# Raw-row logits in groups of four tiles, low weight parts through PSUM, and gathered rows normalised one tile ahead

**Profiler page.** The page is one execution under the profiler, slowest core; times in us unless marked ns, Lnnn a source line. Parts: engine busy times, 40 slices in busy tenths (PEclk is TensorE's granted clock), DMA queues, the critical chain, the costliest instruction groups (busy, mean ns, idle before and its releaser), DMA issues.

```text
span 1477.7 us, 30176 instructions
## 1 busy us (share of the span) xinstructions
PE 1252.8 (85%) x8674; PEld 1037.2 (70%) x8675; DVE 919.7 (62%) x2305; ACT 723.7 (49%) x1864; POOL 751.8 (51%) x614
## 2 busy tenths in 40 slices
PE   2819999999368999999999999999865549999997
PEld 2817888888346767677676777777645438888886
DVE  6483444444348787777777787877757554444443
ACT  3423333433246666666666666666623333333332
POOL 7705677776124343434343434344428416777775
PEclk9999999999679999999999999999995559999999
DMA  8543444444463416060432406051016434444444
GB/s 286 183 125 59 72 75 77 72 74 67 129 152 83 105 43 144 1 165 18 123 61 72 112 24 160 0 148 24 1 57 187 130 123 66 72 75 75 74 72 58
DMA packets 95364, 134.71 MB, mean 91 GB/s; under 512 B 17296, under 2 KB 61072, under 8 KB 95312
## 3 DMA queue, kind: packets, MB, share of 16 engines
q1 hardware_dynamic: 62912, 78.95, 20.7%
q0 software_dynamic: 27264, 37.82, 15.9%
q10 hardware_dynamic: 5136, 17.30, 3.8%
HBM read 72.16 MB, written 61.88 MB: 91 GB/s over the span
## 4 chain that ended last, share of the span: by engine, by line
PE 64%; DVE 16%; ACT 7%; issue 6%; DMA 3%; POOL 2%; POOLq 0%; SPq 0%; ACTq 0%; DVEq 0%; PEldq 0%
PE psum L73 14%; PE psum L75 12%; PE psum L74 12%; PE psum L1327 6%; ACT p_rows L1131 5%; DVE negmax L1222 5%; PE psum L677 4%; PE psum L1339 4%; PE psum L1266 3%; PE psum L604 3%; PE psum L671 2%; PE psum L597 2%; DVE p_rows L1155 2%; PE psum L1274 2%; DVE xf L577 1%
## 5 line engine op out<-in xcount | busy, mean ns | idle before, releaser
L1155 POOL TENSOR_SCALAR p_rows<-p_rows,factor 128x128 f32<-128x128 f32 (+3 forms) x256 | 273.4, 1086 | 412.6 <-DVE factor L1231 412.6
L1131 ACT ACTIVATE p_rows<-psum,negmax 128x512 f32<-128x512 f32 (+3 forms) x512 | 263.3, 534 | 126.1 <-DVE negmax L1222 126.1
L1222 DVE TENSOR_REDUCE negmax<-psum 128x1 f32<-128x512 f32 (+3 forms) x512 | 209.4, 481 | 51.3 <-PE psum L1274 51.3
L701 ACT ACTIVATE h<-psum 128x512 f32<-128x512 f32 x142 | 84.8, 597 | 317.8 <-PE psum L75 317.8
L727 DVE TENSOR_TENSOR xt_lo<-psum,xt_hi 128x256 fp32r<-128x256 f32 x142 | 60.3, 425 | 253.1 <-ACT xt_hi L705 249.8
L415 POOL DMA_INDIRECT xg<-moe_xf,ids x142 | 140.2, 987 | 123.0 <-DVE ids L583 68.9
L1327 PE MATMUL psum<-ident,p_rows 128*128 128x128 f32 x1280 | 165.7, 278 | 26.0 <-ACT p_rows L1131 22.9
L1327 PEld LDWEIGHTS psum<-ident,p_rows 128*128 128x128 f32 x1280 | 146.7, 142 | 42.8 <-ACT p_rows L1131 22.4
L73 PE MATMUL psum<-w_hi,ht_lo 128*128 x568 | 170.8, 301 | 0.2
L74 PE MATMUL psum<-w_lo,ht_hi 128*128 x568 | 158.9, 280 | 0.0
L75 PE MATMUL psum<-w_hi,ht_hi 128*128 x568 | 158.7, 279 | 0.0
(11 more groups left out here) (168 smaller groups left out, 2812.9 us busy)
## 6 DMA issues: line engine op xcount, KB each, us to landing
staged<-in_w ACTq DMA_DIRECT2D x32, 512.0 KB, 3.9
q_rows<-q_rows_d SPq DMA_DIRECT2D x64, 192.0 KB, 5.1
k_rows<-k_rows_d SPq DMA_DIRECT2D x64, 192.0 KB, 5.6
q_rows_d<-xn_or_qk SPq DMA_DIRECT2D x45, 256.0 KB
moe_xf<-xf SPq DMA_DIRECT2D x16, 512.0 KB, 4.4
k_rows_d<-qk_hi SPq DMA_DIRECT2D x30, 256.0 KB
x_rows<-in_x SPq DMA_DIRECT2D x4, 1024.0 KB, 14.0
x_after_first<-x_rows SPq DMA_DIRECT2D x4, 1024.0 KB, 8.8
```

Of the source, the lines that this page charges most:

```text
L1131: last = act.activation(m.rows_of(h)[:, IN_ROWS[i]:IN_ROWS[i] + (i + 1) * P], s[:, AT_QUERY[i]:AT_QUERY[i] + (i + 1) * P], ACT.Exp, bias=m ...
L1155: last = eng.tensor_scalar(m.rows_of(h)[:, cut], m.rows_of(h)[:, cut], m.factor[h % 2][:, i:i + 1], None, ALU.mult)
L1222: dve.tensor_reduce(m.negmax[:, i, h % GH:h % GH + 1], s[:, AT_QUERY[i]:AT_QUERY[i] + (i + 1) * P], AX.X, ALU.max, negate=True).then_inc(s ...
```

**Starting point.**

| What | us |
|---|---|
| median of three runs | 1481.81 |
| the profiled execution, its span | 1479.56, 1477.7 |
| first expert stage: statistics of the first quarter of the rows start | 11.14 |
| logits leave PSUM | 66.97 |
| first gather is issued | 106.78 |
| second expert stage: statistics start | 1100.90 |
| logits leave PSUM | 1163.69 |
| first gather is issued | 1203.43 |

**Computes.**

```python
def _L0_ffn_ref(x, ln_gamma, ln_beta, gate_w, w1, w2):   # x is _layernorm(x) already
    xf = x.reshape(-1, Cc)
    mu = jnp.mean(xf, axis=-1, keepdims=True)
    var = jnp.var(xf, axis=-1, keepdims=True)
    rn = (xf - mu) * jax.lax.rsqrt(var + EPS) * ln_gamma + ln_beta
    logits = rn @ gate_w.T                               # 8 experts
    probs = jax.nn.softmax(logits, axis=-1)
    rw, sel = jax.lax.top_k(probs, 2)
    comb = jnp.sum(jax.nn.one_hot(sel, E) * rw[..., None], axis=1)
    h = jax.nn.gelu(jnp.einsum('nc,efc->enf', xf, w1), approximate=False)
    y = jnp.einsum('enf,ecf->enc', h, w2)
    return jnp.einsum('enc,ne->nc', y, comb).reshape(B, T, Cc)
x = x + 0.5 * _L0_ffn_ref(_layernorm(x), ...)
x = x + _L0_attn_ref(_layernorm(x), ...)
x = x + 0.5 * _L0_ffn_ref(_layernorm(x), ...)
```

**Change tried.** The logits are taken from raw rows: 8 groups of 4 tiles are transposed to PSUM, copied out by ScalarE as two 128x512 pieces, multiplied with the gate as the stationary operand (four tiles to four groups of 32 PSUM partitions), copied by VectorE and transposed back. Mean, both scale factors and beta enter afterwards. Raw rows go to HBM as soon as they are there, with mean and scale factor in two more columns, and VectorE normalises each gathered tile in place, two tiles ahead of its hidden product. The rows that the results are added to are stored before the routing instead of after it. GpSimd makes the low parts of 7 chunks only; the other 9 are formed in PSUM by TensorE (identity times chunk, minus identity times high part), and ScalarE copies them out. The exponential stands behind chunk 9 in ScalarE's list. Six gather buffers take the place of three.

```diff
-XG = 3
-XF = 2
+XG = 6
+GT = 4
+GROUPS = NT // GT
+GE = 32
...
+    BY_POOL = 7
+    EARLY = (2, 3, 4, 5)
+    GROUPS_AT = {1: (0, 1), 2: (2, 3), 3: (4, 5), 5: (6, 7)}
+    EXP_AT = 9
+    BEFORE_RANKS = 4
...
# sync: stores
+        for q, cut in enumerate(quarters):
+            sp.wait_ge(c.x_rows[q], 16)
+            sp.dma_start(rows[:, cut, 0:C], c.x[:, cut, :]).then_inc(self.rows_stored, 16)
+        for cut in quarters:
+            sp.dma_start(there[:, cut, :], c.x[:, cut, :]).then_inc(self.sum_started, 16)
         sp.wait_ge(self.comb_ready, 1)
...
# act_split
+        def leave_psum(g):
+            if g >= 2:
+                act.wait_ge(self.scored, g - 1)
+            for k in range(KC):
+                act.wait_ge(self.x_in_psum, KC * g + k + 1)
+                act.activation(m.xt4[g % 2][:, k, :], self.c.bank[2 * (g % 2) + k], ACT.Copy).then_inc(self.xt_ready, 1)
...
         for n in range(2 * self.NCH):
             act.wait_ge(self.staged_in[n % STAGED], 16 * (n // STAGED + 1))
             act.activation(w[0][:, c * self.CH:(c + 1) * self.CH], m.staged[n % STAGED][:], ACT.Copy)\
                .then_inc(self.hi_done, 1)
+            if n + STAGED - 1 < 2 * self.NCH:
+                if n > self.BY_POOL:
+                    act.wait_ge(self.lo_in_psum, n - self.BY_POOL)
+                elif n:
+                    act.wait_ge(self.lo_done, n)
+                load(n + STAGED - 1)
+            if n > self.BY_POOL:
+                low_part(n - 1)
+            for g in self.GROUPS_AT.get(n, ()):
+                leave_psum(g)
+            if n == self.EXP_AT:
+                act.wait_ge(self.shifted, 1)
+                act.activation(m.ex[:], m.logits[:], ACT.Exp).then_inc(self.ex_ready, 1)
+        low_part(2 * self.NCH - 1)
...
# tensor
+        def low_part(n):
+            i = n - self.BY_POOL
+            pe.wait_ge(self.hi_done, n + 1)
+            if i >= 2:
+                pe.wait_ge(self.lo_left, i - 1)
+            for half in range(2):
+                nc.tensor.matmul(there, c.ident[:], m.staged[n % STAGED][:, cut], start=True, stop=False)
+                last = nc.tensor.matmul(there, m.minus[:], w[0][:, ...], start=False, stop=True)
+            last.then_inc(self.lo_in_psum, 1)
+        for g in range(GROUPS + 3):
+            if g < GROUPS:
+                turn(g)
+            if 1 <= g <= GROUPS:
+                score(g - 1)
+            if g >= 3:
+                by_token(g - 3)
+        pe.wait_ge(self.by_token, GROUPS)
         pe.sem_inc(self.logits_done, 1)
+        for n in range(self.BY_POOL, self.BY_POOL + self.BEFORE_RANKS):
+            low_part(n)
         pe.wait_ge(self.chosen_ready, 1)
         ...
+        for n in range(self.BY_POOL + self.BEFORE_RANKS, 2 * self.NCH):
+            low_part(n)
+        pe.wait_ge(self.lo_left, 2 * self.NCH - self.BY_POOL)
         acc = bank[3][:, 0:NS]
...
# dve_tiles
+        def normalise(n, r):
+            x = m.xg[r % XG]
+            dve.wait_ge(self.gathered[r % XG], 16 * (ROUND // XG * n + r // XG + 1))
+            dve.tensor_scalar(x[:, 0:C], x[:, 0:C], x[:, C + E:C + E + 1], x[:, C + E + 1:XW], ALU.subtract, ALU.mult)\
+               .then_inc(self.xg_ready, 1)
...
+            if not isinstance(j, int) or j + 2 < NS:
+                normalise(n, r + 2)
```

More of the change, by code:

```diff
@@ L33 @@
 NEG = -3.0e38
-XW = C + E
+XW = C + E + 2
 SPARE = N
@@ L99, in __init__ @@
         self.bank = [psum[:, i, :] for i in range(8)]
+        self.pairs = [psum[:, 2 * i:2 * i + 2, :].rearrange("p a b -> p (a b)") for i in range(2)]
+        self.both = psum[:, 6:8, :].rearrange("p a b -> p (a b)")
         self.sets = [psum[:, 3 * i:3 * i + 3, :].rearrange("p a b -> p (a b)") for i in range(2)]
@@ L111, in __init__ @@
         self.gw = sb("gw", [P, KC, E], F32)
-        self.gw_gamma = sb("gw_gamma", [P, KC, E], F32)
+        self.gw_gamma = sb("gw_gamma", [P, KC, GE], F32)
+        self.ones_f = sb("ones_f", [P, P], F32)
         self.at_zero = sb("at_zero", [P, NT], F32)
@@ L122, in __init__ @@
         self.waited = sem("waited")
-    CONSTS = 12
+    CONSTS = 14
     def sync(self, sp):
@@ L141, in pool @@
         c.did(pool.memset(self.zeros[:], 0.0))
+        c.did(pool.memset(self.ones_f[:], 1.0))
+        c.did(pool.memset(self.gw_gamma[:], 0.0))
         c.did(pool.memset(self.fresh[:], 1.0))
@@ L165, in vector @@
         for k in range(KC):
-            dve.tensor_scalar(self.gw_gamma[:, k, :], self.gw[:, k, :], self.gamma[:, k:k + 1], None, ALU.mult)\
+            dve.tensor_scalar(self.gw_gamma[:, k, 0:E], self.gw[:, k, :], self.gamma[:, k:k + 1], None, ALU.mult)\
                .then_inc(self.beta_ready, 1)
@@ L199, in __init__ @@
             self.rstd2 = sb("rstd2", [P, NT], F32)
-            self.xf = [sb(f"xf{i}", [P, 4, C], F32) for i in range(XF)]
-            self.xt4 = [sb(f"xt4_{i}", [P, KC * P], F32) for i in range(4)]
+            shared = [sb(f"xt_or_hot{i}", [P, KC * GT * P], F32) for i in range(HOT)]
+            self.xt4 = [x[:].rearrange("p (k n) -> p k n", k=KC) for x in shared]
+            self.by_expert = [sb(f"by_expert{i}", [P, 2 * P], F32) for i in range(2)]
+            self.minus = sb("minus_ident", [P, P], F32R)
+            self.fixed = sb("fixed", [P, 2, E], F32)
+            self.extra = sb("extra", [P, NT, E + 2], F32)
             self.logits = sb("logits", te, F32)
@@ L226, in __init__ @@
             self.wsel = sb("wsel", [P, NS], F32)
-            free = [x[:].rearrange("p a b -> p (a b)").bitcast(F16) for x in self.xf]
+            free = [x[:].bitcast(F16) for x in shared]
             n = HOT_T * TOPK
@@ L248 @@
     NCH = E * WE // CH
-    EARLY = (3, 4, 5, 6)
-    BEFORE_X = 6
+    BY_POOL = 7
[3 more added lines that the diff above has]
+    BEFORE_RANKS = 4
     def __init__(self, core, mem, tag, sums):
@@ L265, in __init__ @@
         self.hi_done = sem("hi_done")
+        self.minus_ready = sem("minus_ready")
+        self.lo_in_psum = sem("lo_in_psum")
+        self.lo_left = sem("lo_left")
         self.lo_done = sem("lo_done")
@@ L269, in __init__ @@
         self.rstd_ready = sem("rstd_ready")
[L270 to L273, removed]
+        self.var2_ready = sem("var2_ready")
+        self.rstd2_ready = sem("rstd2_ready")
+        self.rows_stored = sem("rows_stored")
+        self.fixed_done = sem("fixed_done")
+        self.fixed_ready = sem("fixed_ready")
+        self.x_in_psum = sem("x_in_psum")
+        self.xt_ready = sem("xt_ready")
         self.scored = sem("scored")
+        self.by_expert_ready = sem("by_expert_ready")
+        self.by_token = sem("by_token")
         self.logits_done = sem("logits_done")
@@ L286, in __init__ @@
         self.landed_counted = sem("landed_counted")
+        self.xg_ready = sem("xg_ready")
         self.gathered = [sem(f"gathered{i}") for i in range(XG)]
@@ L313, in sync @@
         rows = self.xf_d[0:N, :].rearrange("(t p) c -> p t c", p=P)
-        for g in range(NT // 4):
-            sp.wait_ge(self.xf_ready, 4 * (g + 1))
-            sp.dma_start(rows[:, 4 * g:4 * g + 4, 0:C], self.m.xf[g % XF][:]).then_inc(self.xf_stored[g % XF], 16)
-        sp.wait_ge(self.comb_ready, 1)
[L318 to L322, removed]
+        there = self.sums[0][0:N, :].rearrange("(t p) c -> p t c", p=P)
+        quarters = [slice(q * NT // c.QUARTERS, (q + 1) * NT // c.QUARTERS) for q in range(c.QUARTERS)]
+        for q, cut in enumerate(quarters):
[3 more added lines that the diff above has]
+            sp.dma_start(there[:, cut, :], c.x[:, cut, :]).then_inc(self.sum_started, 16)
+        sp.wait_ge(self.comb_ready, 1)
+        sp.dma_start(rows[:, :, C:XW], self.m.extra[:]).then_inc(self.comb_stored, 16)
         for sum_d in self.sums[1:]:
@@ L338, in load @@
                .then_inc(self.staged_in[n % STAGED], 16)
[L340 to L346, removed]
+        def leave_psum(g):
[5 more added lines that the diff above has]
+        def low_part(n):
+            w, c = (m.w1, n) if n < self.NCH else (m.w2, n - self.NCH)
+            i = n - self.BY_POOL
+            act.wait_ge(self.lo_in_psum, i + 1)
+            act.activation(w[1][:, c * self.CH:(c + 1) * self.CH], self.c.pairs[i % 2], ACT.Copy).then_inc(self.lo_left, 1)
         for n in range(STAGED - 1):
@@ L350, in act_split @@
         for n in range(2 * self.NCH):
[L351 to L357, removed]
             w, c = (m.w1, n) if n < self.NCH else (m.w2, n - self.NCH)
@@ L361, in act_split @@
                .then_inc(self.hi_done, 1)
+            if n + STAGED - 1 < 2 * self.NCH:
[12 more added lines that the diff above has]
+        low_part(2 * self.NCH - 1)
     def scalar(self, act):
         self.act_split(act)
-        act.wait_ge(self.shifted, 1)
-        act.activation(self.m.ex[:], self.m.logits[:], ACT.Exp).then_inc(self.ex_ready, 1)
         m = self.m
@@ L388, in low_parts, with again @@
                     .then_inc(self.lo_done, 1)
+        def again(q):
```

(105 more changed lines are left out.)

**Effect.** Run time went up by 1.9%.

The changed kernel takes 1507.2 us, the median of four runs (1506.16 to 1511.05), against 1480.78 us for the kernel before beside it. The ratio is 1.019, with a 95% interval of 1.0157 to 1.0224. The profiled execution has a span of 1504.4 us, 26.7 us more than before.

What follows compares the result with a forecast made beforehand. The prediction took a serial route to the row numbers to bound each prologue and TensorE to bound the loops. Its sum was 1481.8 less two times 13 us, 1456 us, with a range of 1436 to 1474.

Steps and rivals of the forecast that it cites:

- the loops' term: Both expert loops: bound by TensorE as before, normalising in VectorE's idle time, buffers nearly nothing; no time added to the sum.
- the logits would leave PSUM near 41 us: First prologue, scoring: turning raw rows some 17 us earlier, with fewer scoring steps, brings the logits near 41 us.
- the exponential, behind chunk 9 on ScalarE: First prologue: exponential at 55 to 59 us instead of 70.2, a gain of 11 to 15 us.
- the 35 us behind it: First prologue: the stretch from the exponential to the row numbers, claimed to stay at 35 us.
- The loads: Prologue: loads of 3.9 us each share the queues with 8.4 MB of stores that were later before.
- the nine low parts: Prologue, ScalarE: about 1.0 us each, 2.5 to 3.5 us a chunk in all, ending near 75 us.
- each prologue would gain 13 us: Prologues of both expert stages: 13 us in the sum for each, the second gaining about as much as the first.
- stays bound by TensorE: Expert loop: TensorE remains what bounds it, as before the change.
- falls into idle time of VectorE: Expert loop: the normalising, some 0.35 us a tile, fits where VectorE is idle.
- six buffers bring nearly nothing: Expert loop: six gather buffers have nearly no effect on the time.
- The named way to slower: Prologues: load, copies, TensorE in series, 6.5 us a chunk; row numbers 12 us late in each stage, about 1505 us.

**Why the prediction was wrong.**

The prediction had the loop as before: bound by TensorE, with the normalising in idle time of VectorE, so the loops' term was nothing. That is the step that failed. The main cause of the slowdown is where the end of the normalising is waited for. The normalising runs two tiles ahead of the hidden product, but only one ahead of the turn of the same tile, which stands right behind the previous hidden product in TensorE's list. VectorE normalises a gathered tile behind the scaled result `y` of an earlier tile, and `y` waits for that tile's last product on TensorE. TensorE's turn waits for the normalising, and while it waits its instruction list stands still, though its products still run. The list then reaches the loads of the weight offsets and the dispatch of the following products too late, and these lie open ahead of the hidden product. A tile takes 4.00 us instead of 3.59 us on average in the first loop (every second tile is about 0.8 us longer), and the loops lose 25.8 and 24.4 us. With that wait taken away and all of VectorE's work kept, the kernel took 1456.7 us, 50.5 us less than the changed one. With the normalising moved ahead of `y`, and nothing else, it took 1465.3 us. With a wait of the same place added alone to the kernel before, for an operation that ends some 0.25 us sooner, that kernel took 1509.5 us, 28.7 us more; so a late wait by itself is enough for a loss, though this one lost less than the 50 us.

- That the logits would leave PSUM near 41 us instead of 67 was right: 38 us.
- That the exponential, behind chunk 9 on ScalarE, would come at 55 to 59 us was a little too late: it ended at 52.2 us, and VectorE had waited 7.1 us for it. That the 35 us behind it would stay was too short by 4.5 us: VectorE waited 5.1 us for the one-hot sums, which waited for the last low part. The two errors nearly cancelled in the gain of 13.8 us, which is luck. The loads were expected on the same queues as the stores; they had one of their own (q10, 17.3 MB, the stores on q1), and landed after 5.8 us in the median instead of 3.9 us.
- That the nine low parts would end near 75 us was about right: the copy costs 1.0 us as estimated, a chunk came every 3.7 us instead of 2.5 to 3.5, the last copy ended at 78.3 us, and TensorE's one-hot sums began at once behind it.
- That each prologue would gain 13 us was about right: 13.8 and 14.4 us in the changed kernel's profile, but 9 to 10 us in the first and 11 to 13 us in the second prologue of three other kernels with the same prologue.
- That the loop "stays bound by TensorE" and that the normalising "falls into idle time of VectorE" is, as said, the step that failed. The operation's size was right (0.40 us against 0.35), and it did fall into idle time: with the wait gone the mean tile is 3.58 us. But the step of the prediction asked only whether VectorE had room, and not when the operation ends, and which list waits for that end. Its place behind `y` was in the diff.
- That six buffers bring nearly nothing was right: with three the changed kernel took 1508.4 us (one run), with six 1507.2 us.
- The named way to slower, load, copies and products in series at 6.5 us a chunk, gave 1505 us, close to what was measured, but it did not happen; the prologues were faster.

The measured time without the wait, 1456.7 us, is close to the predicted 1456 us; the sum lacked one term of 50 us. That they agree within 1 us is partly luck: in that kernel's profile the two prologues gained 21.8 us and not 26, the loops were 2.7 us shorter than before the change and the attention 1.9 us longer. That normalising ahead of `y`, the same work some 0.5 us earlier, gives 1465.3 us shows how little separates the two: in the kernel before, the list passes the turn 0.50 us after a hidden product has begun (median), and `y` alone takes 0.48 us.

The attention took 4.7 us more in the changed kernel's profile and 1.4 to 2.5 us more in the others; this was not followed up.

**What to carry to other kernels.**

An operation that fits into an engine's idle time is free only if nobody waits for its end: write down where it stands in its list, what the entry ahead of it waits for, and who reads it next. Where an engine's instruction list also loads offsets and dispatches products, its lead over the engine is worth as much as the engine's own time; a wait that costs the engine nothing on the spot can cost it 0.4 us a tile a little later, and the profile then calls it "issue". Put work on an incoming tile ahead of the work on an outgoing one; starting it one tile sooner should do the same, but was not tried here.

**What the runs showed of the hardware.**

A turn whose wait is not yet met holds the instructions behind it in TensorE's list: in 41 of 60 tiles of the changed kernel the one behind it passed 0.05 to 0.08 us after a normalising ended. With the turn waiting for the gather alone, the list passed it 0.50 us after the hidden product began, about 0.5 us before the normalising ended (medians). The Trainium skill's page "Perfetto Trace Analysis", section "Tensor Engine Instruction (MATMUL, LD_WEIGHTS)", has an instruction pushed into a wait queue and the sequencer ready for the next one before the semaphores are met. Here the turn waits for two semaphores, one of them against a count from a register, and the trace shows the list held; the measurement decides. Whether the second wait or the register makes the difference was not tried.

An offset load by TensorE's list takes 0.30 us by itself. In the changed loop, from 120 to 360 us, 57 of the 61 loads for the hidden product overlapped a gather's issue on GpSimd (0.99 us); these had a median of 0.48 us and a longest of 0.64 us. The four that fell within an add's issue took 0.30 us. What counts is when in the gather the load begins: those that began 0.14 to 0.19 us after its start took 0.55 to 0.64 us, those that began 0.31 to 0.44 us after it 0.37 to 0.48 us, and those that began over 0.5 us after it 0.30 to 0.31 us, though the gather was still being issued. In the kernel before with the late wait added, 50 of 62 loads overlapped a gather too, but 33 of them began before it or within 0.06 us of its start, and these took 0.30 to 0.37 us. That the gather's issue is what lengthens the loads was not tried by itself.
